# Attention scores as four 32-row products side by side, weight folds moved ahead, one pool of PSUM banks

## The chip, the cores and the metric

The kernel runs on all 8 cores of one Trainium2 chip. Each core does its own share and no core talks to another. The time of a run is the device time of the slowest core, in microseconds. The profile shows one execution, on core 1, whose first and last instructions are 170.1 us apart.

## What is computed

```python
def _L0_xattn_ref(q, k, v, in_proj_weight, in_proj_bias, out_w, out_b):
    ...
    attn = jnp.einsum('bhtd,bhsd->bhts', qh, kh) * scale
    attn = jax.nn.softmax(attn, axis=-1)
    ctx = jnp.einsum('bhts,bhsd->bhtd', attn, vh)
    ...
    return out
def _L0_ffn_ref(x, weight, aux_weight1, aux_weight2, bias):
    h = jnp.einsum('btc,cd->btd', x, weight)
    h = jnp.einsum('btc,cd->btd', h, aux_weight1)
    h = jnp.einsum('btc,cd->btd', h, aux_weight2)
    return jnp.tanh(h + bias)
x = x + _L0_xattn_ref(_layernorm(x, axis=-1), ctx_1024, ctx_1024, ...)
x = x + _L0_ffn_ref(_layernorm(x, axis=-1), ...)
```

x is 4 x 2048 x 512, the context 4 x 128 x 512, all float32; there are 16 heads of 32. A core has 1024 tokens of one batch and that batch's 128 keys.

## The kernel before, in words

A core works through 4 tiles of 256 tokens, each in two parts of 128. Every large product is made of three float32r products: each operand is split into a high part (a cast, line 272 or the ScalarE copies out of PSUM) and a low part (the difference), and high x high, high x low and low x high are added in PSUM. The three feed-forward weights are folded into one 512 x 512 matrix on the core, in two folds, before any tile needs it.

The steps of TensorE, each named with its tile and its part:

- `WH` and `W.0` are the first fold (w0 with w1, chunk by chunk as weights arrive), `W.1` the second (with w2), `K` and `KT` the keys and their transposes, `V` the values.
- `XT` transposes the normalised x of one 128-token part, `Q` makes 128 of the 512 query columns for 256 tokens.
- `S` (line 691) makes the scores of four heads for 128 tokens: two pairs of heads, for each a product with the keys' high half and one with the low half. One product holds two heads: the 128 contraction rows are the high and low halves of two heads' queries, and the moving keys are laid out with zeros so that the two heads give 256 columns side by side. There are 8 such steps a tile, and 32 in all. They alternate between two PSUM banks.
- `T` (line 704) transposes four 128 x 128 blocks of probabilities into one bank, `X` (line 717) multiplies four heads' probabilities with the values, each head in its own 32 columns of the array (line 728 carries a tile position).
- `O` is the output projection, `Z` the transposes of the second layer norm, `F` the product with the folded matrix.

Around `S`, VectorE takes the maxima of four heads (line 509), ScalarE does four exps with a sum each (line 436), VectorE the reciprocals, GpSimd the division (line 406). ScalarE casts the queries (line 459) in two instructions of 64 partitions, because the high and the low half of a pair of heads have to lie in 128 rows; VectorE makes the low halves likewise (line 532). The keys are placed into their zeroed layout by 16 casts of 32 partitions (line 286) after two memsets (line 391).

Each engine's order is written out by hand as a list of steps in `ORDER`, and the order of the loads in `LOADS`; each engine runs its list strictly in order, and semaphores make a step wait for its inputs and for its bank or buffer to come free. Banks 0 and 1 hold scores, 2 and 3 the transposed probabilities, 4 the context, and 5 to 7 go round all other products: a step waits until the step three places before it in that round has been read (`dense_banks`, line 129).

In the lists of the other engines `hi` and `lo` are the halves of a weight's chunk, `fhi` and `flo` those of a fold's quarter, `xhi`/`xlo`, `qhi`/`qlo`, `chi`/`clo`, `zhi`/`zlo` those of what `XT`, `Q`, `X` and `Z` left, `kbias`, `khi` and `klo` the keys', `xstat` and `xnorm` the first layer norm of a tile, `max`, `exp`, `rec` and `norm` the softmax, and `copy` takes a `T` out of its bank (line 348).

A weight comes as four chunks of 256 KB, a tile of x as 512 KB. Its low parts are made on VectorE or GpSimd (line 277), and a product such as `Q` waits for all four of them.

Of the kernel before, what the change touches and what calls it, by code (L numbers as in the profile page):

```python
# [31 lines left out]
P = 128  # L32
D = 512
# [777 lines left out]
```

## Time and profile before

| | us |
|---|---|
| three runs: lowest, median, highest | 172.19, 173.02, 174.22 |
| the profiled execution's own time | 171.91 |
| span of its slowest core, first to last instruction | 170.1 |
| spans of all cores | 168.0 to 170.1 |

The profiled execution's own time has 1.8 us around the span. The rows below are of core 1 of that execution, but for the first group, which is of the page (core 2, whose span is 170.1 too).

### The profile page before, as it was taken

How to read it: one execution, taken by the hardware profiler on the slowest of the kernel's cores; microseconds unless marked ns; L12 is line 12 of the kernel's file. 1: busy time of each engine (PE TensorE's matmuls, PEld its weight loads, DVE VectorE, ACT ScalarE, POOL GpSimd, SP SyncE). 2: the span in 40 equal slices, each digit the busy share in tenths (PEclk: the TensorE clock that was granted, in tenths of full speed). 3: DMA queues.
4: the chain of work that ended last, by engine and by line, in shares of the span. 5: the costliest groups of instructions: out<-in, count | busy, mean ns of one | idle time of the engine just before them, and what ended most of it. 6: DMA issues, size and time to landing. Idle time of an engine off the chain costs nothing.

```text
span 170.1 us, 3130 instructions; the slowest of 8 cores (168.0 to 170.1 us)
## 1 busy us (share of the span) xinstructions
PE 153.1 (90%) x984; PEld 127.2 (75%) x984; DVE 134.0 (79%) x261; ACT 112.7 (66%) x387; POOL 86.1 (51%) x83
## 2 busy tenths in 40 slices
PE   6849998299939998999999999999999999899990
PEld 6527785299829987888879779787897886588890
DVE  0789999999999799977687869887799597358562
ACT  4075699346846698978988998877998545211421
POOL 8459385689787673782264544433424354112300
PEclk9996999879987999999999999999999999999999
DMA  6799999970000000000000001000000100110113
GB/s 139 230 298 339 346 332 279 294 276 4 0 0 4 0 0 0 6 0 2 0 4 0 0 6 64 0 0 4 0 0 6 62 0 0 61 62 4 62 64 123
DMA packets 6784, 13.05 MB, mean 77 GB/s; under 512 B 880, under 2 KB 1136, under 8 KB 6768
## 3 DMA queue, kind: packets, MB, share of 16 engines
q1 hardware_dynamic: 6768, 12.85, 23.7%
q8 instruction: 8, 0.13, 0.3%
q14 instruction: 8, 0.07, 0.1%
HBM read 10.75 MB, written 2.10 MB: 76 GB/s over the span
## 4 chain that ended last, share of the span: by engine, by line
PE 56%; DVE 26%; issue 6%; DMA 5%; ACT 2%; SPq 1%; DVEq 1%; POOL 0%; ACTq 0%
PE ps L604 33%; PE ps L699 8%; PE ps L713 6%; PE ps L728 5%; DMA wk_raw<-in_wk_t 5%; PE ps L627 4%; DVE q L532 4%; DVE xn L293 2%; DVE w_hi L272 2%; DVE neg_max L509 2%; DVE wo_hi L272 2%; DVE w_lo L277 2%; DVE keys L286 2%; DVE w_lo L487 1%; DVE st L556 1%
## 5 line engine op out<-in xcount | busy, mean ns | idle before, releaser
L406 POOL TENSOR_TENSOR probs<-probs,rden 128x512 f32<-128x512 f32 x32 | 33.9, 1060 | 36.8 <-DVE rden L514 36.8
L436 ACT ACTIVATE probs<-ps,neg_max 128x128 f32<-128x128 f32 x128 | 45.4, 374 | 8.3 <-DVE neg_max L509 6.6
L436 ACT ACTIVATION_READ_ACCUMULATOR probs<-ps,neg_max 128x1 f32 x128 | 27.1, 211 | 0.0
L509 DVE TENSOR_REDUCE neg_max<-ps 128x4 f32<-128x512 f32 x32 | 21.6, 684 | 4.9 <-PE ps L699 4.5
L604 PE MATMUL ps<-xn_t,wq_hi 128*128 128x256 f32 x128 | 21.9, 297 | 3.6 <-POOL wq_lo L277 3.6
L699 PE MATMUL ps<-keys,q 128*128 128x256 f32 x128 | 22.4, 298 | 0.0
L604 PEld LDWEIGHTS ps<-xn_t,wq_hi 128*128 128x128 f32 x128 | 18.2, 200 | 4.8 <-issue 4.8
L699 PEld LDWEIGHTS ps<-keys,q 128*128 128x128 f32 x128 | 18.2, 193 | 2.2 <-issue 1.6
L459 ACT ACTIVATE q<-ps,b_q 64x256 fp32r<-64x256 f32 x32 | 15.1, 472 | 7.1 <-PE ps L604 5.9
L713 PE MATMUL ps<-ident,probs 128*128 128x128 f32 x128 | 19.5, 275 | 0.0
L604 PE MATMUL ps<-wo_hi,ctx_o 128*128 128x512 f32 x64 | 17.8, 399 | 0.6 <-ACT ctx_o L444 0.6
L532 DVE SCALAR_TENSOR_TENSOR q<-ps,b_q,q 64x256 fp32r<-64x256 f32 x32 | 15.5, 484 | 2.2 <-ACT q L459 1.5
L713 PEld LDWEIGHTS ps<-ident,probs 128*128 128x128 f32 x128 | 14.9, 142 | 2.2 <-issue 1.6
L604 PEld LDWEIGHTS ps<-wo_hi,ctx_o 128*128 128x128 f32 x64 | 11.4, 188 | 3.5 <-DVE work L547 1.0
L348 ACT COPY probs_t<-ps 128x512 f32<-128x512 f32 x21 | 12.3, 601 | 1.3 <-PE ps L713 1.2
L329 POOL TENSOR_TENSOR x_sb<-x_sb,b_o 128x512 f32<-128x512 f32 x8 | 10.4, 1308 | 2.9 <-DVE xn L293 2.9
L277 POOL TENSOR_TENSOR w_lo<-w_raw,w_hi 128x512 fp32r<-128x512 f32 x8 | 11.0, 1384 | 1.5 <-ACT w_hi L272 1.0
L547 DVE TENSOR_TENSOR work<-ps,b_f 128x512 f32<-128x512 f32 (+1 forms) x9 | 5.7, 631 | 7.2 <-PE ps L604 4.7
L728 PE MATMUL ps<-probs_t,vals 128*32 128x256 f32 x128 | 10.2, 390 | 1.1 <-DVE ctx_o L518 0.8
L400 POOL TENSOR_TENSOR rstd<-ve,minus_half 128x1 f32<-128x1 f32 x8 | 4.7, 584 | 12.4 <-DVE ve L577 12.4
L604 PE MATMUL ps<-xn_t,wq_lo 128*128 128x256 f32 x64 | 10.5, 288 | 0.0
L444 ACT CAST ctx_o<-ps 128x256 fp32r<-128x256 f32 x16 | 6.1, 379 | 6.7 <-PE ps L728 6.5
(108 smaller groups left out, 322.7 us busy)
## 6 DMA issues: line engine op xcount, KB each, us to landing
w_raw<-in_w SPq DMA_DIRECT2D x8, 256.0 KB, 9.8
x_sb<-in_x SPq DMA_DIRECT2D x4, 512.0 KB, 13.0
out_y<-work SPq DMA_DIRECT2D x7, 256.0 KB, 2.1
w_raw<-in_w_t SPq DMA_DIRECT2D x4, 256.0 KB, 8.7
wk_raw<-in_wk_t SPq DMA_DIRECT2D x4, 256.0 KB, 7.8
wv_raw<-in_wv_t SPq DMA_DIRECT2D x4, 256.0 KB, 9.3
wo_raw<-in_wo_t SPq DMA_DIRECT2D x4, 256.0 KB, 12.2
wq_raw<-in_wq_t SPq DMA_DIRECT2D x4, 256.0 KB, 10.0
```

Source lines behind the costliest of these rows:

```text
L277: eng.tensor_tensor(lo[w][:, part], raw[w][:, part], hi[w][:, part].bitcast(F32), ALU.subtract).then_inc(w_lo[w][k], 1)
L329: eng.tensor_tensor(x_sb[t][:, s], x_sb[t][:, s], b_o[:], ALU.add).then_inc(biased, 1)
L348: copy(probs_t[:, c % 2, 2 * pair:2 * pair + 2].rearrange("p h t -> p (h t)"), ps[:, PT_BANKS[pair]]).then_inc(copied[i], 1)
L406: nc.gpsimd.tensor_tensor(probs[:, c % 2, s], probs[:, c % 2, s], rden[:, n].unsqueeze(2).to_broadcast([P, HG, KEYS]), ALU.mult).then_inc( ...
L436: last = nc.scalar.activation(probs[:, c % 2, s, h], ps[:, SCORE_BANKS[s], h * KEYS:(h + 1) * KEYS], ACT.Exp, bias=neg_max[:, n, h:h + 1], ...
L459: last = nc.scalar.activation(q[rows, c, pair], bank("Q", t, c)[rows, 0:TOK], ACT.Identity, bias=b_q[rows, c:c + 1])
L509: nc.vector.tensor_reduce(neg_max[:, n], by_head(ps[:, SCORE_BANKS[n % SUB]]), AX.X, ALU.max, negate=True).then_inc(max_done, 1)
L532: last = nc.vector.scalar_tensor_tensor(out=q[other, c, pair], in0=bank("Q", t, c)[rows, 0:TOK], scalar=b_q[rows, c:c + 1], in1=q[rows, c, ...
L604: last = nc.tensor.matmul(dst, lhs(a, k), rhs(b, k), start=(j == 0 and k == 0), stop=(j == len(passes) - 1 and k == C - 1))
L699: last = nc.tensor.matmul(ps[:, SCORE_BANKS[s], pair * 2 * KEYS:(pair + 1) * 2 * KEYS], q[:, c, pair, s * P:(s + 1) * P], keys[:, half, pa ...
L713: last = nc.tensor.transpose(ps[:, PT_BANKS[pair], (h * SUB + s) * P:(h * SUB + s + 1) * P], probs[:, c % 2, s, 2 * pair + h], ident[:])
L728: last = nc.tensor.matmul(ps[HD * h:HD * (h + 1), CTX_BANK, 0:TOK], vals[:, f:f + HD], probs_t[:, c % 2, h], start=True, stop=True, tile_p ...
```

## The change

- A step `S` now makes eight heads for 256 tokens, half a tile. For each of the four pairs (128 query columns, 128-token part) and each of the three passes it issues four products of 32 rows and 128 columns, one for each head, at tile positions 0, 32, 64 and 96, into four different banks. That is 48 products a step, 8 steps in all. The query halves are full tiles of their own (two sets, for even and odd tiles), the keys are used as they come, and the zeroed layout, its memsets and its 16 casts are gone.
- Query casts and query low parts are one instruction of 128 partitions each instead of two of 64.
- Maxima, exps, reciprocals and divisions keep their number and size, but a unit is now one head of four (128-token part, column group) combinations, so that each reads one bank. All four units of a half wait for that half's `S`, and the next `S` waits for the exps of all four.
- `X` makes eight heads in one step and one bank, with one copy out instead of two; its probabilities are kept in two buffers.
- Banks 0 to 3 hold scores; 4 to 7 go round everything else, `T`, `X` and `V` too.
- The orders and the loads are new: w0, w1 and w2 are loaded ahead of wq, both folds come before the first `Q`, and `V` comes after the first `S`. A weight that is waited for whole has one semaphore instead of four.

```diff
-PAIRS = HG // 2
+HALVES = 2
+CH = C // HALVES
...
-UNITS = C * SUB
+SLOTS = CH * SUB
+UNITS = HALVES * HG
...
-SCORE_BANKS = (0, 1)
-PT_BANKS = (2, 3)
-CTX_BANK = 4
-DENSE_BANKS = (5, 6, 7)
-K_BANK, KT_BANK = SCORE_BANKS
-XT0_BANKS = PT_BANKS
-V_BANK, Q0_BANK = PT_BANKS
-W01_BANKS = (CTX_BANK, *DENSE_BANKS)
+SCORE_BANKS = (0, 1, 2, 3)
+POOL_BANKS = (4, 5, 6, 7)
+K_BANK, KT_BANK, *XT0_BANKS = SCORE_BANKS
+Q0_BANK = XT0_BANKS[1]
...
 LOADS = """
+wk.2 w1.0 w0.0 w1.1 w0.1 w1.2 x0 w0.2 w1.3 wk.0 w0.3 ctx wk.3 wk.1 w2.0 w2.3 w2.2 w2.1 wq.1 wq.2 wv.0 x1 bk wv.1
+wq.3 wo.3 wo.0 wq.0 wv.3 bq wv.2 x2 bf x3 bo wo.2 bv wo.1
...
     "tensor": """
+        WH.0.0 W.0.0 WH.0.1 W.0.1 WH.0.2 W.0.2 WH.0.3 W.0.3 XT.0.0 XT.0.1 K.0.0 K.0.1 K.0.2 K.0.3 W.1.0 W.1.1 W.1.2
+        W.1.3 KT.0.0 Q.0.0 Q.0.1 Q.0.2 XT.1.0 Q.0.3 S.0.0 XT.1.1 V.0.0 Q.1.0 Q.1.1 Q.1.2 S.0.1 Q.1.3 T.0.0 T.0.1
+        T.0.2 T.0.3 XT.2.0 XT.2.1 T.0.4 T.0.5 S.1.0 Q.2.0 Q.2.1 T.0.6 T.0.7 X.0.0 Q.2.2 Q.2.3 X.0.1 S.1.1 O.0.0
+        T.1.0 T.1.1 O.0.1 Z.0.0 S.2.0 T.1.2 T.1.3 T.1.4 T.1.5 F.0.0 T.1.6 T.1.7 XT.3.0 X.1.0 XT.3.1 X.1.1 S.2.1
+        Q.3.0 Q.3.1 O.1.0 O.1.1 T.2.0 T.2.1 T.2.2 S.3.0 Z.0.1 Z.1.0 Q.3.2 Q.3.3 F.0.1 T.2.3 T.2.4 T.2.5 T.2.6 F.1.0
+        T.2.7 T.3.0 X.2.0 X.2.1 S.3.1 Z.1.1 O.2.0 O.2.1 T.3.1 T.3.2 T.3.3 T.3.4 F.1.1 T.3.5 T.3.6 T.3.7 X.3.0 X.3.1
+        Z.2.0 O.3.0 O.3.1 F.2.0 Z.2.1 Z.3.0 Z.3.1 F.2.1 F.3.0 F.3.1 F.3.2
...
     "vector": """
+        lo.w1.1 hi.w0.1 lo.w0.1 hi.w1.2 xstat.0.0 lo.w0.2 lo.w1.3 hi.w0.3 xnorm.0.1 lo.w0.3 lo.wk.0 xnorm.0.0
+        lo.ctx.0 hi.wk.1 hi.w2.0 flo.0.0 lo.w2.0 lo.w2.3 lo.w2.2 lo.w2.1 flo.0.1 flo.0.2 flo.0.3 xstat.1.0 xlo.0.0
+        xlo.0.1 hi.wq.3 kbias.0.0 hi.wv.1 lo.wq.2 xnorm.1.0 xnorm.1.1 lo.wq.0 hi.wv.2 flo.1.0 flo.1.1 flo.1.2
+        flo.1.3 xstat.2.0 lo.wv.2 klo.0.0 qlo.0.0 qlo.0.1 qlo.0.2 lo.wv.3 lo.wv.0 lo.wv.1 max.0.0 max.0.1 xlo.1.0
+        xlo.1.1 max.0.2 max.0.3 qlo.0.3 xnorm.2.0 vals.0.0 rec.0.0 xstat.3.0 qlo.1.0 qlo.1.1 qlo.1.2 rec.0.1 rec.0.2
+        rec.0.3 max.0.4 max.0.5 max.0.6 max.0.7 copy.0.0 qlo.1.3 rec.0.4 rec.0.5 copy.0.1 copy.0.2 copy.0.3 lo.wo.0
...
-    order = [("W", 0, W01_BANKS.index(b)) for b in DENSE_BANKS]
+    order = [("W", 0, c) for c in range(C)]
-        if name in ("O", "Z", "F") or (name, t) == ("W", 1) or (name == "XT" and t) or (name == "Q" and (t or n)):
+        if name in ("V", "T", "X", "O", "Z", "F") or (name, t) == ("W", 1) or (name == "XT" and t) or (name == "Q" and (t or n)):
-    bank = {step: DENSE_BANKS[i % len(DENSE_BANKS)] for i, step in enumerate(order)}
-    return bank, dict(zip(order[len(DENSE_BANKS):], order))
+    bank = {step: POOL_BANKS[i % len(POOL_BANKS)] for i, step in enumerate(order)}
+    return bank, dict(zip(order[len(POOL_BANKS):], order))
...
+        q = [[sb(f"q{h}{i}", [P, C, TOK], F32R) for h in (HI, LO)] for i in range(2)]
+        probs = sb("probs", [P, UNITS, SLOTS, KEYS])
+        neg_max, den, rden = (sb(n, [P, UNITS, SLOTS]) for n in ("neg_max", "den", "rden"))
...
+                wait(act, ready["T"], UNITS, t - 1, n)
+                for i in range(SLOTS):
+                    last = nc.scalar.activation(probs[:, n, i], by_slot(ps[:, SCORE_BANKS[n % HG]])[:, i], ACT.Exp,
+                                                bias=neg_max[:, n, i:i + 1], accum_out=den[:, n, i:i + 1])
...
+                wait(act, ready["S"], HALVES, t - 2, c // CH)
+                nc.scalar.activation(q[t % 2][HI][:, c], bank("Q", t, c)[:, 0:TOK], ACT.Identity,
+                                     bias=b_q[:, c:c + 1]).then_inc(q_hi, 1)
...
+                nc.vector.scalar_tensor_tensor(out=q[t % 2][LO][:, c], in0=bank("Q", t, c)[:, 0:TOK],
+                                               scalar=b_q[:, c:c + 1], in1=q[t % 2][HI][:, c].bitcast(F32),
+                                               op0=ALU.add, op1=ALU.subtract).then_inc(q_lo, 1)
...
-            def scores(t, n):
-                c, s = divmod(n, SUB)
-                pe.wait_ge(k_placed, 2 * 2 * HG)
-                wait(pe, q_lo, C, t, c)
-
-                wait(pe, exp_done, UNITS, t if n >= SUB else t - 1, (n - SUB) % UNITS)
-                for pair in range(PAIRS):
-                    for half in (HI, LO):
-                        last = nc.tensor.matmul(ps[:, SCORE_BANKS[s], pair * 2 * KEYS:(pair + 1) * 2 * KEYS],
-                                                q[:, c, pair, s * P:(s + 1) * P], keys[:, half, pair, c],
-                                                start=(half == HI), stop=(half == LO))
+            def scores(t, half):
+                pe.wait_ge(k_lo, 1)
+                wait(pe, q_lo, C, t, CH * (half + 1) - 1)
+
+                wait(pe, exp_done, UNITS, t if half else t - 1, (half * HG - 1) % UNITS)
+                for i in range(SLOTS):
+                    c, s = divmod(i, SUB)
+                    for a, b in RHS_LOW_LAST:
+                        for h in range(HG):
+                            rows = slice(HD * h, HD * (h + 1))
+                            last = nc.tensor.matmul(by_slot(ps[:, SCORE_BANKS[h]])[:, i],
+                                                    q[t % 2][a][rows, CH * half + c, s * P:(s + 1) * P],
+                                                    keys[b][rows, CH * half + c], start=((a, b) == RHS_LOW_LAST[0]),
+                                                    stop=((a, b) == RHS_LOW_LAST[-1]), tile_position=(HD * h, 0))
                 return last
 
-            def transpose_probs(t, i):
-                c, pair = divmod(i, PAIRS)
-                wait(pe, norm_done, UNITS, t, c * SUB + SUB - 1)
-                if (t, i) == (0, 0):
-                    pe.wait_ge(vals_done, 1)
-
-                wait(pe, copied[(i - PAIRS) % len(copied)], 1, t if c else t - 1, 0)
-                for h in range(2):
-                    for s in range(SUB):
-                        last = nc.tensor.transpose(ps[:, PT_BANKS[pair], (h * SUB + s) * P:(h * SUB + s + 1) * P],
-                                                   probs[:, c % 2, s, 2 * pair + h], ident[:])
+            def transpose_probs(t, n):
+                dst = dense_bank("T", t, n)
+                wait(pe, norm_done, UNITS, t, n)
+                for i in range(SLOTS):
+                    last = nc.tensor.transpose(by_slot(dst)[:, i], probs[:, n, i], ident[:])
                 return last
 
-            def context(t, c):
+            def context(t, half):
+                dst = dense_bank("X", t, half)
                 pe.wait_ge(vals_done, 1)
-                for pair in range(PAIRS):
-                    wait(pe, copied[c * PAIRS + pair], 1, t, 0)
-
-                if t or c:
-                    wait(pe, ctx_lo, C, t if c else t - 1, (c - 1) % C)
-                else:
-                    wait(pe, fold_lo, C, 0, W01_BANKS.index(CTX_BANK))
-                for h in range(HG):
-                    f = (c * HG + h) * HD
-                    last = nc.tensor.matmul(ps[HD * h:HD * (h + 1), CTX_BANK, 0:TOK], vals[:, f:f + HD],
-                                            probs_t[:, c % 2, h], start=True, stop=True, tile_position=(0, HD * h))
+                for n in range(half * HG, (half + 1) * HG):
+                    wait(pe, copied[n], 1, t, 0)
+                for c in range(CH):
+                    for h in range(HG):
+                        f = ((CH * half + c) * HG + h) * HD
+                        last = nc.tensor.matmul(dst[HD * h:HD * (h + 1), c * TOK:(c + 1) * TOK], vals[:, f:f + HD],
+                                                probs_t[half][:, c, h], start=True, stop=True,
+                                                tile_position=(0, HD * h))
                 return last
 
```

## Rows read from the trace of the kernel before

**Rows 1.** The page's busy time of each engine: us, share of the span, instructions.
```profile
PE 153.1 (90%) x984; PEld 127.2 (75%) x984; DVE 134.0 (79%) x261; ACT 112.7 (66%) x387; POOL 86.1 (51%) x83
```

**Rows 2.** Busy time by stretch; the columns are in its first line.
```profile
core 1: us, PE busy (x) PEld busy (x) DVE busy (x) ACT busy (x) POOL busy (x), PEclk, DMA share, GB/s
...
20.00:33.40 13.40, 9.11 (x41) 6.96 (x40) 13.12 (x19) 11.11 (x19) 7.62 (x6) 1.00 0.98 309
33.40:37.50 4.10, 4.03 (x21) 4.06 (x22) 4.10 (x7) 1.35 (x3) 4.08 (x3) 0.58 0.97 310
...
50.00:80.00 30.00, 28.72 (x215) 25.92 (x216) 25.82 (x58) 23.50 (x90) 18.49 (x18) 0.94 0.01 2
...
166.20:170.10 3.90, 0.14 (x2) 0.00 (x0) 1.18 (x3) 0.79 (x2) 0.00 (x0) 1.00 0.37 134
```

**Rows 3.** The same view, one stretch: first query product to last product.
```profile
33.40:166.20 132.80, 128.61 (x884) 108.65 (x884) 105.50 (x223) 91.83 (x353) 64.85 (x62) 0.97 0.07 24
```

**Rows 4.** The chain that ended last, in order: start us, us, what.
```profile
36.33 1.20 DVE w_lo L487 x2
...
93.14 1.42 PE ps L604 x12
...
102.03 0.67 PE ps L699 x4
102.70 0.44 PE ps L713 x4
103.14 0.47 PE ps L699 x4
...
104.49 2.76 PE ps L604 x12
107.25 0.57 PE ps L728 x8
```

**Rows 5.** TensorE's instructions in order: start us, us, line, form, idle before.
```profile
33.47 0.83 PE L604 MATMUL ps<-xn_t,wq_hi 128*128 128x256 f32 x4 [3.79 <-POOL wq_lo L277]
...
50.54 0.72 PE L627 MATMUL ps<-ident,xn 128*128 128x128 f32 x4 [2.34 <-DVE xn L293]
```

**Rows 6.** TensorE's weight loads in order: the eight of one X.
```profile
86.83 0.16 PEld L728 LDWEIGHTS ps<-probs_t,vals 128*32 128x32 f32 x8 [0.17 <-issue]
```

**Rows 7.** Instructions by line and form: count, busy us, mean ns, idle before.
```profile
L509 DVE TENSOR_REDUCE neg_max<-ps 128x4 f32<-128x512 f32 x32 | 21.6, 684 | 5.3 <-PE ps L699 4.7
...
L699 PEld LDWEIGHTS ps<-keys,q 128*128 128x128 f32 x128 | 18.2, 193 | 2.2 <-issue 1.6
...
L532 DVE SCALAR_TENSOR_TENSOR q<-ps,b_q,q 64x256 fp32r<-64x256 f32 x32 | 15.5, 483 | 2.2 <-ACT q L459 1.5
...
L459 ACT ACTIVATE q<-ps,b_q 64x256 fp32r<-64x256 f32 x32 | 15.1, 471 | 7.4 <-PE ps L604 6.2 <-issue 1.0
...
L518 DVE TENSOR_TENSOR ctx_o<-ps,ctx_o 128x256 fp32r<-128x256 f32 x16 | 6.7, 419 | 1.1 <-ACT ctx_o L444 0.8
...
L286 DVE CAST keys<-keys 32x512 fp32r<-32x512 f32 x8 | 5.8, 724 | 0.2
...
L272 DVE CAST w_hi<-w_raw 128x512 fp32r<-128x512 f32 x4 | 5.3, 1325 | 5.1 <-DMA w_raw<-in_w 5.1
...
L728 PEld LDWEIGHTS ps<-probs_t,vals 128*32 128x32 f32 x128 | 2.6, 107 | 4.4 <-issue 3.9
...
L272 DVE CAST wq_hi<-wq_raw 128x512 fp32r<-128x512 f32 x2 | 0.8, 421 | 0.0
```

**Rows 8.** ScalarE's instructions in order, idle before and what ended it.
```profile
10.30 0.62 ACT L270 CAST ctx_t_hi<-ctx_raw 128x512 fp32r<-128x512 f32 x1 [0.54 <-DMA ctx_raw<-in_ctx_t]
...
18.47 0.62 ACT L272 CAST wv_hi<-wv_raw 128x512 fp32r<-128x512 f32 x1 [1.54 <-DMA wv_raw<-in_wv_t]
...
41.14 0.37 ACT L436 ACTIVATE probs<-ps,neg_max 128x128 f32<-128x128 f32 x1 [0.62 <-DVE neg_max L509]
...
42.53 0.95 ACT L459 ACTIVATE q<-ps,b_q 64x256 fp32r<-64x256 f32 x2
```

More of the change, by code:

```diff
@@ L110 @@
+        arg.3.1 res2.3.0 arg.3.2 res2.3.2
 """,
     "gpsimd": """
[L112 to L115 removed]
@@ L240, in build @@
         biased = sem("biased")
-        out_done = [sem(f"out_done{s}") for s in range(SUB)]
+        out_done = [sem(f"out_done{n}") for n in range(SUB + 1)]
         y_done, arg_done, tanh_done = sem("y_done"), sem("arg_done"), sem("tanh_done")
@@ L254, in build @@
             "F": lambda eng, t, n: wait(eng, arg_done, SUB, t, n), "W": lambda eng, j, c: wait(eng, fold_lo, C, j, c),
+            "V": lambda eng, *_: eng.wait_ge(vals_done, 1), "T": lambda eng, t, n: wait(eng, copied[n], 1, t, 0),
+            "X": lambda eng, t, half: wait(eng, ctx_lo, HALVES, t, half),
         }
@@ L340, in result, with ctx_half, copy_probs_t @@
             wait(eng, tanh_done, SUB, t, n)
-            eng.tensor_tensor(work[:, s, cols], work[:, s, cols], x_sb[t][:, s, cols], ALU.add).then_inc(out_done[s], 1)
-        def copy_probs_t(eng, copy, t, i):
-            c, pair = divmod(i, PAIRS)
-            wait(eng, ready["T"], C * PAIRS, t, i)
-            wait(eng, ready["X"], C, t if c >= 2 else t - 1, (c - 2) % C)
-            copy(probs_t[:, c % 2, 2 * pair:2 * pair + 2].rearrange("p h t -> p (h t)"),
-                 ps[:, PT_BANKS[pair]]).then_inc(copied[i], 1)
+            eng.tensor_tensor(work[:, s, cols], work[:, s, cols], x_sb[t][:, s, cols], ALU.add).then_inc(out_done[n], 1)
+        def ctx_half(part, half):
+            return ctx_o[part][:, CH * half:CH * (half + 1)].rearrange("p c t -> p (c t)")
+        def copy_probs_t(eng, copy, t, n):
+            half, h = divmod(n, HG)
+            wait(eng, ready["T"], UNITS, t, n)
+            wait(eng, ready["X"], HALVES, t - 1, half)
+            copy(probs_t[half][:, :, h], bank("T", t, n).rearrange("p (c t) -> p c t", c=CH)).then_inc(copied[n], 1)
         block = ctx.enter_context(nc.Block())
@@ L546, in tanh_argument @@
                 store_done(dve, t, s)
-                nc.vector.tensor_tensor(work[:, s, cols], bank("F", t, n)[:, 0:cols.stop - cols.start], b_f[:, cols],
-                                        ALU.add).then_inc(arg_done, 1)
+                nc.vector.tensor_tensor(work[:, s, cols], bank("F", t, n)[:, 0:cols.stop - cols.start],
+                                        b_f[:, cols], ALU.add).then_inc(arg_done, 1)
             def statistics_x(t, _):
@@ L621, in wait_weight @@
             def wait_weight(w):
-                for landed in w_lo[w]:
-                    pe.wait_ge(landed, 1)
+                pe.wait_ge(whole_lo[w], C)
             def transposes(dst, src):
@@ L645, in values @@
             def values(*_):
-                wait(pe, xn_lo, SUB, 0, 0)
+                dst = dense_bank("V", 0, 0)
                 pe.wait_ge(w_lo["ctx"][0], 1)
                 wait_weight("wv")
-                return product(ps[:, V_BANK], weight("ctx"), weight("wv"))
+                return product(dst, weight("ctx"), weight("wv"))
             def fold_chunk(k, passes):
```

186 lines of the change are left out of this document (64 added, 122 removed).

## The prediction

> **What bounds the kernel now.** I began with the busy times: TensorE is busy for 90% of the span, VectorE 79%, ScalarE 66% [rows 1]. A mean over stages says little, so I cut the span into stretches [rows 2]. Until 33.4 us the kernel lives on its loads: the DMA engines are 98% busy, VectorE works 13.12 of the 13.4 us from 20.0, and TensorE only 9.11. From 33.4, where the first `Q` starts, to 166.2, where the last product ends, TensorE is busy 128.6 of 132.8 us [rows 3]. In that stretch the chain that ended last runs through TensorE nearly without a break, and gives the full-speed price of each step [rows 4]: `Q` 1.42 us, `S` 0.47, `T` 0.44, `X` 0.57, a product of twelve 512-column parts (`O`, `F`, `V`, one quarter of `W.1`) 2.76. After the last product 3.9 us are left for the end. TensorE's own waits are few: 3.79 us for the low half of wq, at the end of the load stage, and 2.34 us for the normalised x of tile 1 [rows 5]. So the time is: when the first `Q` can start, plus the work that TensorE then still has, plus its waits, plus 3.9.
>
> **The work left after the first Q.** Of the 128.6 us, 1.7 are lost at a mean granted clock of 0.58 (0.42 of 4.1 us) and 1.8 at 0.94 (0.06 of 30 us) [rows 2]; 125.1 are left at full speed. `W.1` was in there and moves ahead of it: 4 x 2.76 = 11.0 off. `V` moves in: 2.75 on. `X` leaves eight of its sixteen changes to tiled work: an `S` that follows an `X` takes 0.67 instead of 0.47 [rows 4], so 8 x 0.2 = 1.6 off. That gives 115.3, if a burst of scores costs what it replaces.
>
> **The scores.** Before, half a tile has four `S` of 0.47, 1.88 us. After, it is 48 products of 32 rows and 128 columns, that is 12 groups of four that may run side by side, and 0.2 for the change to tiled work and back. No row shows a product in 32 rows. From below: today's product takes 117 ns (0.47 over four) for 256 columns, and four side by side at half the columns could take 59 ns: 0.9 us a burst. From above: four one after another at 117 ns are 468 a group: 5.8 us a burst. The nearest row for running side by side is `X`, whose eight weight loads lie within 0.16 us [rows 6] although each takes 107 ns [rows 7]: four column tiles load and run together. The nearest row for size is today's `S`, with the same 128 columns of weights, at 117 ns. I take 117 and a fifth more for the waits between a group's loads and its products: 140 ns, 12 x 0.14 + 0.2 = 1.88 us, just what is replaced. The bounds over eight bursts are -7.8 and +31.4 us.
>
> The Trainium skill, "TensorE: Matmul & The Clock Gate", section "Measured speedup vs the span model", has four row tiles of 512 columns at 3.07 times the speed of one after another; with this trace's 117 ns that would be 152 ns a group and 1.2 us more in all, an estimate that no row here can confirm, as none is tiled by rows.
>
> **What comes off the other engines.** VectorE's 32 query instructions of 483 ns become 16 of about 419 (its 128x256 form), 8.8 us less; its eight key casts go, 5.8 us; ScalarE's 32 of 471 become 16, some 8 us [rows 7]. From 33.4 on TensorE's work covers all of that, so I count it as nothing there; without that cover it would be at most the 8.8 us. The key casts lay in VectorE's full stretch before the first `Q`, and there they count, in the start below. Steps of unchanged size (maxima, exps, divisions, transposes) cost what they did.
>
> **The new wait.** A burst needs all four exp units of the half before it. Its chain is the burst 1.9, a maximum 0.69 [rows 7], four units of 1.39 (from 41.14 to 42.53 us) [rows 8] and 0.3 for hand-overs: 8.4 us. TensorE has 115.3 / 8 = 14.4 us of work a half, so the wait is covered by the products between the bursts, with 6 us to spare, most of which ScalarE's copies and casts take up. Queued behind a waiting `S` is everything on TensorE. The cover is thin in the first tile: after `S.0.1` come only one `Q`, six `T` and two `XT` (0.44 each), 4.9 us, and I count 2.3 us of waiting there. Another 1.0 before `S.0.0`, whose second query low half stands in VectorE's list behind the low halves of the fold, the statistics of tile 2, a low half of wv and the keys' low half. After 2.34 idle us before 50.54 the clock fell once [rows 2, 5]; I count one such fall, 1.8, and 1.0 for the rest. Together 6.1 us.
>
> **The start.** The loads go in list order. The sixth 256-KB unit of the old list had landed at 10.30, the fifteenth at 18.47, 0.91 us each [rows 8]; later at 309 GB/s 0.85 each [rows 2]. So w2 (its last chunk is the 19th unit now) is there at 21.9 and wq (30th) at 31.2. VectorE decides instead: after x0 (eighth unit, 12.1) its list has sixteen steps up to the last low half of w2. Twelve are of 0.6 (two in 1.20) [rows 4], three are casts of 0.42 or, at other times, 1.33 [rows 7], and the statistics I put at 2 us, an estimate from their several instructions: ready at 22.6 to 25.3. `W.1` then starts at about 25.5, while TensorE has been through `W.0` and `K`, and ends at 36.5; `KT` 0.44; the first `Q` at 37.0, 3.6 us later than now. The low halves of wq are made by 34 to 37 in the same list. If VectorE is slower, the start slips us for us: the late end is 41.
>
> **The sum.** 37.0 + 115.3 + 6.1 + 3.9 = 162.3 us of span, against 170.1. With the 1.8 around it 164.1, against the profiled execution's own 171.91. The median of the runs, 173.02, lies 1.1 above that execution; I add the same: 165.2 us.
>
> **The rivals.**
>
> *Loads in the open.* If a group of four cannot load its weights under the group before it, each group has a load of 193 ns [rows 7] and four starts of 8 ns ((160 - 107) / 7) [rows 6, 7] in front: 225 ns, 2.9 us a burst, 8.2 more in all: 173.4 us. For it: 384 loads instead of 128, each of as many columns, and products of half the columns to hide them under. Against: today's `S` hides its loads.
>
> *One after another.* The four row tiles do not run side by side: 48 x 117 ns + 0.2 = 5.8 us a burst, 31.4 more: 196.6 us, clearly slower. The change turns into a loss by this mechanism from 221 ns a group on (140, and 7.8 us over 96 groups). For it: no row of this kernel shows row tiles at work, and the count of products triples. Against: the loads of `X`. By the section "LDWEIGHTS (loading the stationary operand)" of the same page a load takes as long for 32 rows as for 128, 107 ns by its formula; 48 of them in a row would be 5.1 us a burst, and the sum 191 us by it.
>
> *The bank chain or the start is late.* All four banks turn over together, so a queue order that misses its place by 2 us does so at every burst: five later bursts make 10 us, 175 us. Or the first `Q` starts at 41: 169. For it: VectorE's list is strictly ordered and was 98% busy before the first `Q`; in the first half of tile 3 ScalarE has some 4.5 us of casts, copies and a tanh between its exps, which brings the chain to 12.9 of the 14.4 us. Against: no half reaches 14.4 by this sum.
>
> **How the numbers follow.** Forecast, 165.2 us, 0.54. Loads in the open, 173.4, 0.18. One after another, 196.6, 0.10. Chain or start late, 169 to 177, 0.18. About 1% (1.7 us) is what a measurement of this kernel can tell from no change. Faster by more: all of the forecast, 0.04 of the second case and 0.06 of the last, 0.64. Within 1%: 0.08 and 0.07, 0.15. Slower: 0.06, 0.05 and the 0.10, 0.21. The range is 158 (groups at 59 ns) to 178 us (loads in the open and a start 4 us late); it leaves out only the 0.10 and the tail of the lower bound. The forecast's own range is 159 to 171.
>
> **What would show it.** Right: `W.1` done by 37 us, the first `Q` near 37; a burst of scores of about 1.9 us, with weight loads of four heads starting within some 30 ns; no TensorE wait over 1 us after 65 us. Wrong: bursts of 3 us or more; TensorE idle before several bursts with exps named as the releaser; a first `Q` after 40.

## The result and the profile after

The median fell from 173.12 us (172.19 to 174.22, four runs) to 157.48 us (156.72 to 158.32, four runs): a ratio of 0.9095, 95% interval 0.9024 to 0.9167. The direction was forecast and the size was not: 165.2 us was given, and 157.48 lies half a microsecond below the low end of the range. The profiled execution took 158.32 us, with a span of 156.5 us on core 3, the slowest. All rows of after are of that core. In several of the experiments some runs had some of their cores at a lower clock throughout; those runs are left out of the times given, and where no run was free of it, the spans of the other cores stand for the kernel.

The busy times of the page come first, as in [rows 1]:

```profile
PE 145.7 (93%) x1240; PEld 122.8 (78%) x1240; DVE 113.6 (73%) x239; ACT 93.4 (60%) x349; POOL 77.6 (50%) x77
```

VectorE has 20.4 us less to do, ScalarE 19.3, TensorE only 7.4. The stretches, cut at the first `Q` and at the last product as in [rows 2, 3], show where the 13.6 us of span came from (columns as in [rows 2]):

```profile
24.00:36.90 12.90, 12.36 (x57) 9.91 (x56) 10.97 (x22) 5.87 (x12) 3.43 (x3) 1.00 0.97 308
36.90:152.10 115.20, 113.34 (x1107) 96.24 (x1105) 89.83 (x195) 77.94 (x322) 63.87 (x59) 1.00 0.05 17
152.10:156.50 4.40, 0.00 (x1) 0.00 (x0) 0.96 (x3) 0.47 (x2) 0.72 (x1) 0.99 0.40 119
```

The middle stretch was 132.8 us [rows 3] and is 115.2 now, 17.6 less. The first `Q` comes 3.5 us later, and the tail is 0.5 longer. Inside the middle stretch TensorE was idle for 4.2 us and is idle for 1.9; its mean clock was 0.97 and is 1.00 (on this core). TensorE's instructions in order show the steps that the forecast named:

```profile
25.55 1.17 PE L576 MATMUL ps<-w_hi 128*128 128x512 f32 x4 [0.54 <-DVE w_lo L273]
...
36.55 0.60 PE L598 MATMUL ps<-ident,keys_full 128*128 128x128 f32 x4
36.91 0.72 PE L576 MATMUL ps<-xn_t,wq_hi 128*128 128x256 f32 x4
...
43.18 1.56 PE L671 MATMUL ps<-keys,q 32*128 32x128 f32 x48
44.67 0.66 PE L598 MATMUL ps<-ident,xn 128*128 128x128 f32 x4
...
52.48 1.56 PE L671 MATMUL ps<-keys,q 32*128 32x128 f32 x48
53.97 0.74 PE L576 MATMUL ps<-xn_t,wq_hi 128*128 128x256 f32 x4
...
57.62 0.66 PE L681 MATMUL ps<-ident,probs 128*128 128x128 f32 x4 [0.66 <-DVE q L507]
...
58.94 0.66 PE L598 MATMUL ps<-ident,xn 128*128 128x128 f32 x4 [0.22 <-DVE probs_t L339]
...
61.05 1.56 PE L671 MATMUL ps<-keys,q 32*128 32x128 f32 x48 [0.26 <-ACT probs L419]
...
118.91 0.63 PE L598 MATMUL ps<-ident,work 128*128 128x128 f32 x4 [0.41 <-DVE work L310]
```

`W.1` runs from 25.55 to 36.55, the first `Q` starts at 36.91. A burst of scores holds TensorE for 1.49 us, from 43.18 to the next step's start at 44.67. Where before there was a wait of 2.34 us for the normalised x [rows 5], the longest one after the first `Q` is now 0.66 us, and the longest after 65 us is 0.41. The new wait, for the exps of the half before (0.26 us in front of 61.05), decides at one burst of eight. Instructions by line and form, as in [rows 7]:

```profile
L487 DVE TENSOR_REDUCE neg_max<-ps 128x4 f32<-128x512 f32 x32 | 20.5, 679 | 1.0 <-PE ps L671 1.0
...
L576 PEld LDWEIGHTS ps<-xn_t,wq_hi 128*128 128x128 f32 x128 | 16.8, 188 | 0.7 <-DVE q L507 0.4
...
L671 PE MATMUL ps<-keys,q 32*128 32x128 f32 x384 | 12.5, 274 | 0.3 <-ACT probs L419 0.3
...
L671 PEld LDWEIGHTS ps<-keys,q 32*128 32x128 f32 x384 | 11.4, 186 | 2.3 <-issue 2.0
...
L440 ACT ACTIVATE q<-ps,b_q 128x256 fp32r<-128x256 f32 x16 | 7.7, 508 | 5.3 <-issue 2.8 <-PE ps L576 2.5
L507 DVE SCALAR_TENSOR_TENSOR q<-ps,b_q,q 128x256 fp32r<-128x256 f32 x16 | 7.1, 475 | 2.3 <-ACT q L440 2.2
```

A score product is listed with 274 ns and its load with 186. The busy column shows that they overlap: 384 products are busy for 12.5 us together. The weight loads of one burst, all 48 and then the first four alone, against the eight of an `X` in [rows 6]:

```profile
43.18 1.42 PEld L671 LDWEIGHTS ps<-keys,q 32*128 32x128 f32 x48
```

```profile
43.18 0.19 PEld L671 LDWEIGHTS ps<-keys,q 32*128 32x128 f32 x4
```

Four loads of some 186 ns lie within 0.19 us, so they start within some 10 ns of each other (the forecast's sign was 30). The loads of four row tiles run at once, and 48 of them take 1.42 us, 30 ns each.

### The profile page after: what moved, and what is told of

Read it like the earlier page. It is cut to its first block, busy times and chain, and to the rows that moved or that the text cites. A ratio compares the mean times of both kernels' runs of the same rounds, so it can differ in the third digit from the quotient of the medians.

```text
span 156.5 us, 3485 instructions; the slowest of 8 cores (154.2 to 156.5 us)
## 1 busy us (share of the span) xinstructions
PE 145.7 (93%) x1240; PEld 122.8 (78%) x1240; DVE 113.6 (73%) x239; ACT 93.4 (60%) x349; POOL 77.6 (50%) x77
## 4 chain that ended last, share of the span: by engine, by line
PE 43%; ACT 6%; POOL 4%; DVE 3%; issue 2%; DMA 2%; DVEq 0%; POOLq 0%
PE ps L576 28%; PE ps L671 5%; PE ps L681 5%; ACT probs L419 4%; PE ps L692 4%; POOL x_sb L316 2%; PE ps L598 2%; DMA out_y<-work 2%; POOL work L328 1%; DVE ctx_o L496 1%; POOL probs L393 1%; DVE zn_t_lo L513 0%; DVE neg_max L487 0%; DVEq L545 0%; ACT ctx_o L427 0%
## 5 line engine op out<-in xcount | busy, mean ns | idle before, releaser
L393 POOL TENSOR_TENSOR probs<-probs,rden 128x512 f32<-128x512 f32 x32 | 33.4, 1061 | 22.4 <-DVE rden L492 22.3
L419 ACT ACTIVATION_READ_ACCUMULATOR probs<-ps,neg_max 128x1 f32 x128 | 32.0, 250 | 0.0
L681 PE MATMUL ps<-ident,probs 128*128 128x128 f32 x128 | 16.4, 275 | 0.7 <-DVE q L507 0.7
L339 ACT COPY probs_t<-ps 128x512 f32<-128x512 f32 x14 | 8.0, 615 | 10.5 <-PE ps L681 10.4
L671 PEld LDWEIGHTS ps<-keys,q 32*128 32x128 f32 x384 | 11.4, 186 | 2.3 <-issue 2.0
L671 PE MATMUL ps<-keys,q 32*128 32x128 f32 x384 | 12.5, 274 | 0.3 <-ACT probs L419 0.3
L273 DVE TENSOR_TENSOR w_lo<-w_raw,w_hi 128x512 fp32r<-128x512 f32 x9 | 6.6, 757 | 8.4 <-ACT w_hi L268 8.4
L339 DVE COPY probs_t<-ps 128x512 f32<-128x512 f32 x18 | 11.9, 677 | 0.3 <-PE ps L681 0.2
L440 ACT ACTIVATE q<-ps,b_q 128x256 fp32r<-128x256 f32 x16 | 7.7, 508 | 5.3 <-issue 2.8
L446 ACT CAST zn_t_hi<-ps 128x512 fp32r<-128x512 f32 x6 | 3.6, 618 | 9.7 <-PE ps L598 9.7
L451 ACT ACTIVATE work<-work 128x512 f32<-128x512 f32 (+1 forms) x9 | 5.5, 610 | 6.3 <-DVE work L521 6.3
## 6 DMA issues: line engine op xcount, KB each, us to landing
wo_raw<-in_wo_t SPq DMA_DIRECT2D x4, 256.0 KB, 12.9
```

The lines of the kernel that those rows point to most:

```text
L273: eng.tensor_tensor(lo[w][:, part], raw[w][:, part], hi[w][:, part].bitcast(F32), ALU.subtract).then_inc(whole_lo[w] if w in WHOLE else w_ ...
L339: copy(probs_t[half][:, :, h], bank("T", t, n).rearrange("p (c t) -> p c t", c=CH)).then_inc(copied[n], 1)
L393: nc.gpsimd.tensor_tensor(probs[:, n], probs[:, n], rden[:, n].unsqueeze(2).to_broadcast([P, SLOTS, KEYS]), ALU.mult).then_inc(norm_done, 1)
L419: last = nc.scalar.activation(probs[:, n, i], by_slot(ps[:, SCORE_BANKS[n % HG]])[:, i], ACT.Exp, bias=neg_max[:, n, i:i + 1], accum_out=d ...
L440: nc.scalar.activation(q[t % 2][HI][:, c], bank("Q", t, c)[:, 0:TOK], ACT.Identity, bias=b_q[:, c:c + 1]).then_inc(q_hi, 1)
L671: last = nc.tensor.matmul(by_slot(ps[:, SCORE_BANKS[h]])[:, i], q[t % 2][a][rows, CH * half + c, s * P:(s + 1) * P], keys[b][rows, CH * ha ...
```

## The experiments

Each kernel is one edit away from the changed kernel, but for the second, which is an edit of the kernel before. Span means that of a core; the changed kernel's cores have 154.2 to 156.5 us.

**1. The second fold back behind the first scores.** In the orders of TensorE, ScalarE and VectorE, `W.1` and its casts go back behind the first scores, about where the kernel before had them.

```diff
-... K.0.3 W.1.0 W.1.1 W.1.2 W.1.3 KT.0.0 ...
-S.0.0 XT.1.1 V.0.0 Q.1.0 Q.1.1 Q.1.2 S.0.1 Q.1.3 ... S.1.0 Q.2.0
+... K.0.3 KT.0.0 ...
+S.0.0 XT.1.1 W.1.0 V.0.0 W.1.1 Q.1.0 Q.1.1 Q.1.2 S.0.1 W.1.2 Q.1.3 ... S.1.0 W.1.3 Q.2.0
```

> The changed kernel with the four steps W.1 put back behind the first scores (after XT.1.1, V, S.0.1 and S.1.0), with their casts and low halves; loads and all else as changed. Theory (TensorE is the bound from the first query product on, and the fold's 11.0 us were moved into the load stage): the first query product comes 2 to 4 us earlier, 11.0 us of products are added behind it, so 7 to 9 us slower than the changed kernel, about 165 us. Rival (the fold's place is worth little, the gain comes from the scores and from what left the other engines): within 2 us of the changed kernel, 157 to 160 us.

Measured: spans of 165.2 to 166.7 us on die 1 (cores 4 to 7), against 154.2 to 155.2 there with the changed kernel, so about 11 us more, above the theory's 7 to 9. TensorE on core 5, and its stretches:

```profile
30.73 1.12 PE L598 MATMUL ps<-ident,keys_full 128*128 128x128 f32 x4 [6.11 <-DVE keys_full L471]
34.06 1.19 PE L576 MATMUL ps<-xn_t,wq_hi 128*128 128x256 f32 x4 [2.21 <-DVE wq_lo L273]
```

```profile
24.00:33.00 9.00, 1.73 (x7) 0.91 (x5) 8.89 (x18) 4.93 (x10) 3.39 (x3) 0.82 0.97 293
33.00:45.00 12.00, 10.94 (x105) 10.78 (x106) 7.75 (x17) 3.37 (x7) 2.34 (x2) 0.71 0.40 125
```

The first `Q` starts only 1.7 us earlier than on core 5 of the changed kernel (34.06 against 35.74). TensorE waits 6.11 us for the keys' bias and 2.21 for the low half of wq, both made by VectorE, which works 8.89 of the 9 us before 33. TensorE works 1.73 of them, and then goes through the first products at a mean clock of 0.71. Ahead of the first `Q`, where TensorE would idle, the fold costs those 1.7 us; behind it, its full 11.0 and a slower start.

**2. The kernel before with the folds early, and nothing else.** w2 is loaded ahead of wv and wq, and `W.1` stands behind `W.0.3`, ahead of `V` and the first `Q`; its casts and low halves move up in the other engines' lists.

```diff
-w0.2 w1.3 wv.3 wv.2 wv.0 wo.0 wq.1 wq.3 wq.2 wq.0 w2.0 w2.2 bv wo.2 bq w2.3 x3 w2.1 bo
+w0.2 w1.3 w2.0 w2.3 w2.2 w2.1 wv.3 wv.2 wv.0 wo.0 wq.1 wq.3 wq.2 wq.0 bv wo.2 bq x3 bo
-W.0.3 V.0.0 Q.0.0
+W.0.3 W.1.0 W.1.1 W.1.2 W.1.3 V.0.0 Q.0.0
```

> The kernel before with w2 loaded ahead of wv and wq and the four steps W.1 ahead of V and the first query product; scores, keys and banks as before. Theory: 11.0 us of products leave the stage in which TensorE is the bound, but VectorE's list, full with key casts, brings the first query product 5 to 8 us later: 3 to 6 us faster than before, 167 to 170 us. Rival (the fold's place is worth little, or the old start has no room for it): no faster than before, 173 us or more.

Measured: 178.84, 179.48 and 179.51 us, a ratio of 1.041 (1.0366 to 1.0454), and spans of 174.4 to 177.1: longer by some 7 us. TensorE on core 0:

```profile
39.19 1.20 PE L604 MATMUL ps<-w_hi 128*128 128x512 f32 x4 [2.43 <-DVE wf_lo L487]
...
46.38 0.64 PE L604 MATMUL ps<-xn_t,wq_hi 128*128 128x256 f32 x4
```

The last quarter of `W.1` waits for a fold's low half in the round of three banks, and VectorE makes placed keys and casts of wv and wq between the fold's low halves. The first `Q` starts at 46.38, 12.9 us later than before [rows 5]. Behind it TensorE is busy for 10.6 us less (118.0 on core 0), but idle for 4.7 us more (8.9 against 4.2, with one wait of 3.7 us for the normalised x): as I read it, the fold's quarters had filled waits there. So only 5.9 us of the 12.9 come back. In the old structure, in this order, the early fold is a loss; whether another order would make it pay wasn't tried.

**3. The four heads one after another.** In each group of 12 products, all three passes of one head come before the next head's, so that neighbouring products share their row tile.

```diff
-for a, b in RHS_LOW_LAST:
-    for h in range(HG):
+for h in range(HG):
+    for a, b in RHS_LOW_LAST:
```

> The changed kernel with the loops over heads and passes exchanged, so that the three products of one head, in one row tile, follow each other, and then the next head. Theory (the changed burst of 1.49 us is short because four row tiles load and run at once): in turn a product takes 105 to 117 ns, a burst 5.0 to 5.6 us, 28 to 33 us slower, 186 to 190 us. Rival (the order does not matter, products of different row tiles overlap anyway within the queue, or the wait is covered by the other engines): under 8 us slower.

Measured: 157.38 us, and spans of 154.1 to 156.0 on six cores of the profiled run, as the changed kernel. On core 0 a burst holds TensorE for 1.52 us:

```profile
43.04 1.58 PE L671 MATMUL ps<-keys,q 32*128 32x128 f32 x48
44.56 0.66 PE L598 MATMUL ps<-ident,xn 128*128 128x128 f32 x4
```

My theory, that only neighbouring products run side by side, fell. The rival came out: in the two orders tried, the order of the products within a burst makes no difference.

**4. Every group of scores twice.** The twelve products of each of the four combinations are issued two times.

```diff
-for i in range(SLOTS):
+for i in [n for n in range(SLOTS) for _ in range(2)]:
```

> The changed kernel with every group of score products issued twice, 96 products a burst instead of 48, the second set over the first. Theory (TensorE is the bound, each group costs its 111 ns): 12 x 0.111 x 8 = 10.7 us slower, 168 us. Rival (the chain of maxima and exps, or the other engines, set the time, with spare TensorE time around the bursts): 0 to 4 us slower.

Measured: 167.64 and 167.91 us, spans of 163.5 to 165.8, about 10 us more, as the theory had it. On core 3:

```profile
43.58 2.90 PE L671 MATMUL ps<-keys,q 32*128 32x128 f32 x96
```

The burst is busy for 2.90 us in place of 1.56, so eight of them add 10.7. What TensorE gets more to do, the time gets longer: TensorE is the bound.

**5. All heads in the first row tile.** Every product takes rows 0 to 31 at tile position 0; the scores of the other three heads of a group are not computed.

```diff
-rows = slice(HD * h, HD * (h + 1))
+rows = slice(0, HD)
-tile_position=(HD * h, 0)
+tile_position=(0, 0)
```

> The changed kernel with all 48 products of a burst in the first row tile: every head takes the rows of the first head of its group, so the scores of the other three are not computed. Count, columns, banks and order stay. Theory (a row tile takes about 112 ns for one load and product, and the burst is short because four row tiles do that at once): 48 x 0.112 = 5.4 us a burst instead of 1.49, 31 us slower, about 188 us. Rival (the queue hides loads and products of one row tile too, or the time is not TensorE's): under 10 us slower.

Measured: 232.61 to 238.95 us in six runs, with a mean clock of 0.72 to 0.88 on every core of each. The spans of the profiled run are 212.2 to 232.0. TensorE on core 3, whose span is the shortest, and its stretches:

```profile
42.64 7.88 PE L671 MATMUL ps<-keys,q 32*128 32x128 f32 x48
50.45 1.11 PE L598 MATMUL ps<-ident,xn 128*128 128x128 f32 x4
...
60.50 5.57 PE L671 MATMUL ps<-keys,q 32*128 32x128 f32 x48
66.00 1.22 PE L576 MATMUL ps<-xn_t,wq_hi 128*128 128x256 f32 x4
```

```profile
42.60:50.50 7.90, 7.90 (x50) 7.74 (x49) 2.05 (x4) 0.95 (x2) 0.27 (x1) 0.69 0.01 3
50.50:56.00 5.50, 5.50 (x17) 4.49 (x17) 4.53 (x8) 4.40 (x24) 2.08 (x1) 0.52 0.00 0
```

The first burst takes 7.81 us, 163 ns a product. In it the granted clock is 0.69, so 112 ns a product at full speed (7.81 x 0.69 / 48). The second has a granted clock of 1.00 and takes 5.50 us, 115 ns a product. That is the price which the theory gave. The rest of the loss, 25 of 56 us on this core, is the clock, which the theory left out: from the first `Q` to the last product (36.37 to 208.39) TensorE idles for 0.7 us only, and its 171.3 busy us have a mean clock of 0.83, a loss of some 29. The clock falls in the first burst and behind the second, though TensorE doesn't pause, and the `V` behind the first runs at 0.52. A group of four in four row tiles takes 1.49 / 12 = 124 ns, changes to tiled work included: four run for little more than the price of one.

**6. The sixteen key casts back.** They write a tile that nobody reads, and `S` waits for them; the two memsets are back too. The scores still use the plain keys.

```diff
-pe.wait_ge(k_lo, 1)
+pe.wait_ge(k_placed, 2 * 2 * HG)
-klo.0.0 qlo.0.0
+klo.0.0 kpl.0.7 kpl.0.1 kpl.0.2 kpl.0.4 kpl.0.6 kpl.0.0 kph.0.3 kph.0.0 qlo.0.0
-qhi.0.3 xhi.1.0
+qhi.0.3 kph.0.6 kph.0.2 kph.0.4 kph.0.1 kpl.0.5 kpl.0.3 kph.0.7 kph.0.5 xhi.1.0
```

> The changed kernel with the 16 casts of the keys' halves put back, into a tile that no product reads, 8 on VectorE between the keys' low half and the first query low half, 8 on ScalarE behind the queries of tile 0; the first scores wait for all 16. Theory (TensorE is the bound from the first query product on, and what delays the first scores is not made up): 8 casts of 0.42 to 0.72 us on VectorE, 3 to 6 us slower, 160 to 164 us. Rival (the first scores have slack, later steps absorb it): within 1.5 us of the changed kernel.

Measured: spans of 164.0 to 164.5 on cores 2, 3, 6 and 7, some 9 us more. TensorE on core 2:

```profile
48.76 2.83 PE L687 MATMUL ps<-keys,q 32*128 32x128 f32 x48 [5.74 <-ACT placed L283]
51.52 1.11 PE L614 MATMUL ps<-ident,xn 128*128 128x128 f32 x4
52.28 1.92 PE L592 MATMUL ps<-wv_hi,ctx_t_hi 128*128 128x512 f32 x4
```

The loss is above the theory's 3 to 6 us; the wait alone, 5.7, lies within, though it ends on ScalarE's casts and not on VectorE's, from which the theory took its price. The theory left out what follows the wait: the granted clock is 0.51 from 47 to 54 us, the burst takes 2.83 us in place of 1.56 and the first third of `V` 1.92 in place of 1.17. This wait cost its own length and more.

**7. Query casts and low parts in halves of 64 partitions again.** On both engines 32 instructions in place of 16.

```diff
-nc.vector.scalar_tensor_tensor(out=q[t % 2][LO][:, c], ...).then_inc(q_lo, 1)
+for rows in (slice(0, P // 2), slice(P // 2, P)):
+    last = nc.vector.scalar_tensor_tensor(out=q[t % 2][LO][rows, c], ...)
+last.then_inc(q_lo, 1)
```

(ScalarE's cast likewise.)

> The changed kernel with each query cast and each query low part in two instructions of 64 partitions, as before. Theory (covered by TensorE's work): 0 to 1.5 us slower, 157 to 159 us. Rival (ScalarE's and VectorE's shorter lists are a part of the gain): 4 us slower or more.

Measured: the fastest run 168.5 us, spans of 164.3 to 166.5, some 10 us more. The theory, which was the prediction's "I count it as nothing there", fell.

**8. and 9. Halves on VectorE alone, and on ScalarE alone.** One half each of the edit above.

> The changed kernel with only VectorE's query low parts back in two instructions of 64 partitions each (32 of about 481 ns where there were 16 of 475, so VectorE has 8.3 us more in its list); ScalarE's casts stay whole. The run with both halved cost 10 us. Theory: VectorE's list carries it, because the waits that grew there (products for q's low half 1.2, scores for it 1.0, transposes behind it 2.1, context low halves 1.4) all end on VectorE: spans of 162 to 165 us, 8 to 10 above the changed kernel's 154.2 to 156.5. Rival: it is the sum of both lists, each half of it: spans of 159 to 161. Second rival: ScalarE's casts carry it, as the low half is made from what ScalarE has cast: spans below 157.

> The changed kernel with only ScalarE's query casts back in two instructions of 64 partitions each (32 of about 471 ns where there were 16 of 508, so ScalarE has 7 us more in its list); VectorE's low parts stay whole. Theory, VectorE's list carries the cost: spans of 155 to 157 us, at most 1.5 above the changed kernel's. Rival, half each: 159 to 161. Second rival, ScalarE carries it: 162 to 165.

Measured: with VectorE's halves 167.45 and 168.31 us and, in the second of these, spans of 163.1 to 166.3; with ScalarE's 163.21 and 163.55 us, ratio to the kernel before 0.9418 (0.9313 to 0.9522), and spans of 158.2 to 161.4. VectorE's 16 additional instructions cost about 9 us, ScalarE's between 4 and 5, and both together 10. The first theory holds for VectorE and misses for ScalarE, where the rival's 159 to 161 came out; so the two shares don't add. The stretch from first `Q` to last product on core 3, for the kernels 7, 8 and 9 in this order (the changed kernel's is above):

```profile
36.92:162.75 125.83, 117.37 (x1107) 98.35 (x1105) 99.15 (x211) 86.70 (x338) 64.51 (x60) 0.97 0.04 15
```

```profile
37.13:160.81 123.68, 115.52 (x1107) 97.19 (x1104) 99.86 (x211) 78.23 (x322) 64.51 (x60) 0.99 0.05 16
```

```profile
36.46:155.70 119.24, 114.81 (x1107) 97.49 (x1105) 89.78 (x195) 86.61 (x338) 64.26 (x60) 0.99 0.05 19
```

Stretch less TensorE's busy time is its idle time: 8.5, 8.2 and 4.4 us, against 1.9. TensorE is also busy for 4.0, 2.2 and 1.5 us longer, at mean clocks of 0.97 and 0.99. With VectorE's halves TensorE's waits on core 3 end on VectorE's products, or on GpSimd's division behind them:

```profile
PE ps L683 <- DVE q L508: 2.0, 3, 1.3
...
PE ps L683 <- POOL probs L393: 1.4, 3, 0.8
...
PE ps L673 <- DVE q L508: 1.0, 1, 1.0
PE ps L578 <- DVE ctx_o L496: 1.0, 1, 1.0
```

No single wait is longer than 1.3 us. VectorE has 99.9 us of work in 123.7 and is idle for a fifth of the time, so it isn't short of time as a whole. My reading is that its list is in order: a step that has to wait holds up the steps behind it, and TensorE waits for one of those. No run here changes VectorE's order to show it.

**10. Scores with 256 moving columns.** Each product takes two column groups of keys where it took one, and so computes other sums than the scores.

```diff
-by_slot(ps[:, SCORE_BANKS[h]])[:, i], ... keys[b][rows, CH * half + c]
+by_slot(ps[:, SCORE_BANKS[h]])[:, min(i, SLOTS - 2):min(i, SLOTS - 2) + 2], ... keys[b][rows, CH * half:CH * half + 2]
```

> The changed kernel with 256 moving columns in each score product instead of 128 (the keys of two column groups, so the scores hold wrong sums besides); loads, count and order stay. Theory (in one row tile the load and the product of 128 columns follow each other, some 55 ns each, which makes the 112 ns of a group): 53 ns more a group, 96 groups, 5.1 us slower, 162 to 163 us. Rival (a group's 112 ns are the load alone and the product lies under it): 0 to 1 us slower.

Measured: 157.70, 157.71 and 158.45 us, ratio to the kernel before 0.9138 (0.907 to 0.9206), spans of 154.0 to 155.9: no change. The burst on core 3 holds TensorE for 1.61 us:

```profile
42.14 1.68 PE L671 MATMUL ps<-keys,q 32*128 32x256 f32 x48
43.75 0.66 PE L598 MATMUL ps<-ident,xn 128*128 128x128 f32 x4
```

Twice the columns cost 0.12 us a burst, so from 128 to 256 the moving columns don't set the price of a group. The theory of a load and a product in series fell. What does set the price isn't shown: the 128 weight columns of a load are the same in every run.

**11. Three banks for all else.** The round has banks 5 to 7; bank 4 serves only the first quarter of `W.0`.

```diff
-POOL_BANKS = (4, 5, 6, 7)
+POOL_BANKS = (5, 6, 7)
-order = [("W", 0, c) for c in range(C)]
+order = [("W", 0, c) for c in range(1, C)]
+bank_of["W", 0, 0] = 4
```

> The changed kernel with the round of all products but scores cut from four banks to three (5 to 7); bank 4 serves only the first quarter of W.0. Every transposed block, context, value and dense product then waits for the reading of the step three places before it instead of four. Theory: the fourth bank hides a copy or a cast of 0.6 us plus its hand-over behind each of some 70 products of the round, and where two short steps follow each other (T after T at 0.66 us) three banks no longer do: 3 to 6 us more, spans of 158 to 162, with waits of T, X and O on VectorE's and ScalarE's reads spread through the span. Rival: two products ahead are enough, as three banks were before, and the readers are not late: spans below 157, no such waits above 1 us in all.

Measured: 184.85 to 186.16 us in five runs, spans of 178.9 to 183.8 in the profiled one. The direction is the theory's, the size is some four times its upper end. Core 3, the stretch from first `Q` to last product, and TensorE's largest waits:

```profile
39.70:175.13 135.43, 122.75 (x1107) 101.35 (x1105) 88.92 (x192) 78.39 (x322) 64.25 (x60) 0.95 0.04 13
```

```profile
PE ps L577 <- DVE wf_lo L466: 3.2, 1, 3.2
PE ps L577 <- DVE q L508: 2.8, 2, 2.5
...
PE ps L693 <- DVE ctx_o L497: 1.8, 1, 1.8
```

Against the changed kernel the first `Q` comes 2.8 us later (the 3.2 us wait; the kernel of experiment 2 has one of 2.43 in the same place), TensorE is idle for 10.8 us more and busy for 9.4 us more, most of that at a clock of 0.95, and the tail is 0.6 shorter: 22.4 us, the difference of the spans. The orders were written for four banks. What an order made for three would reach wasn't tried.

## Why the prediction missed its range

Two terms of the sum were mis-sized, the waits by 4.2 us and the bursts of scores by 3.1, and the step from one execution to the median by 1.9. Of the mechanism, three things held: the fold fits into the load stage, the four heads run side by side, and TensorE bounds the rest. The reason for counting the other engines' shorter lists as nothing did not hold (below).

**The start came out on time, in part by luck.** `W.1` runs from 25.55 to 36.55 (forecast 25.5 to 36.5), the first `Q` starts at 36.91 (37.0). The limit named for it, VectorE's last low half of w2, is what ended the 0.54 us of waiting in front of `W.1`. But it was done at 25.4, the late end of the forecast's 22.6 to 25.3, for another reason: the casts took 0.42 us and not 1.33, and VectorE waited 3.0 us in between, 2.00 of them for ScalarE's copy of the first fold, which the forecast didn't have. The forecast also counted the 2 KB of bk as a 256-KB unit; wv's chunk at 18.47 is the fourteenth, which makes 1.02 us a unit. Nothing hung on that.

**The work behind it was 2.0 us too high, in one term 3.1.** The step that failed is "I take 117 and a fifth more for the waits between a group's loads and its products: 140 ns". A burst took 1.49 us where 1.88 was forecast, eight of them 3.1 us less. There are no such waits: the loads of four row tiles run together and under the products of other row tiles, in both orders tried (experiment 3), and 128 more columns are hidden too (experiment 10). Without the fifth the term would have been 12 x 0.117 + 0.2 = 1.60 us, a tenth of a microsecond off.

The rest of TensorE's work was 1.1 us longer than forecast. Counted from start to start at full speed, without idle time, the transposes `T` and `XT` take 19.3 us, before 16.5; the `X` take 7.7, before 9.2. Of the steps that the sum left alone, no other moved by more than 0.3. Before, most `T` and `XT` stood alone between products (the `T` at 102.54 takes 0.36 us up to the `S` at 102.90); now they stand in rows (the four from 81.47 to 83.19 take 0.43 each) or ahead of an `X` (the `XT` at 86.93 takes 0.53). That their place is the cause isn't tested by a run of its own.

The Trainium skill, "TensorE: Matmul & The Clock Gate", section "Measured speedup vs the span model", with 3.07 times for four row tiles of 512 columns, would have made it 152 ns a group, an estimate from 117 ns a product. This trace doesn't agree for 128 columns: 124 ns a group, against 115 for one product alone (experiment 5), is 3.7 times. By the Trainium skill, same page, section "LDWEIGHTS (loading the stationary operand)", a load of 32 rows takes as long as one of 128. Here the trace agrees, 186 and 188 ns in the listing above, but the 5.1 us a burst that the prediction drew from it came out as 1.49, as loads of different row tiles overlap.

**The waits were 4.2 us too high, the largest miss.** The step that failed is the list of four that makes "Together 6.1 us"; the stretch has 1.9. The 1.0 before `S.0.0` is not there. The 2.3 after `S.0.1` are 1.14 (0.66, 0.22 and 0.26). By the forecast's own terms that wait was 8.4 - 1.9 - 4.9 = 1.6 us; the other 0.7 have no reason given. The chain of burst, maximum and exps took 8.57 us, from 52.48 to 61.05. Its part behind the burst was 7.1 us, where 6.5 was forecast, and its cover was mis-sized: "4.9 us" of products between the bursts were 5.9 (61.05 - 53.97 - 1.14). The fall of the clock, 1.8 us, was carried over from the kernel before, where it followed a wait of 2.34 us [rows 5]; no wait of the changed kernel behind the first `Q` is as long as a third of that, and its clock stays at 1.00. The rest, 1.0, is 0.7, no wait of it over 0.41.

**The tail and the median.** The tail was 4.4 us and not 3.9. The step "lies 1.1 above that execution; I add the same" failed by 1.9 us: the profiled execution of after is the slowest of its four, 0.84 above the median. What is a fact of one draw was carried over as if it belonged to the kernel.

**The sum of these.** -0.1 for the start, -3.1 for the bursts, +1.1 for the rest of the work, -4.2 for the waits, +0.5 for the tail: -5.8, from 162.3 to 156.5 us of span. With 1.9 for the median it is 7.7, from 165.2 to 157.5.

**"I count it as nothing there" holds for the sum and fails as a reason.** TensorE was idle for so little because the lists of the other engines are shorter. Put the query halves back and 10 us come back (experiment 7), the key casts, behind the first `Q` in that run, 9 (experiment 6). The prediction bounded the halves with 8.8 us "without that cover", and the cover turned out to be nearly gone: VectorE's halves alone cost about 9 of the 10 (experiment 8).

**The rivals.** "Loads in the open" had 225 ns a group and "One after another" 468; measured were 124. What the second describes is experiment 5, where it costs more than its 31.4 us as the clock falls too. The chain held up one burst, by 0.26 us; the start was on time.

**The range** took its low end, 158, from groups at 59 ns alone and kept all 6.1 us of waits. By its own sum that end is 157.4 (165.2 - 7.8), so it was rounded inwards; the measured 157.48 lies just inside 157.4, but by shorter waits and not by groups at 59 ns. The waits needed a lower bound of their own: at nothing they alone take the forecast to 159.1.

**The gain is not the sum of its parts.** Undoing one thing costs 11 us (fold), 9 (key casts), 10 (query halves) and 22 (fourth bank, with orders made for four). That is more than three times the 15.6 us which the whole change gains, and the fold's move in the old kernel, in the one order tried, is a loss of 4%. I read this so: each part is worth its price only while the others keep TensorE from waiting. No version tried here beats the changed kernel.

## What to carry to other kernels

When one engine is busy for 98% of a stretch, an instruction taken off another engine is not free of value: price it by putting it back. Here 16 more VectorE instructions cost 9 us, most of it in waits of TensorE of 1.3 us at most, and one wait of 5.7 us cost 9. Products of few contraction rows can be put side by side in row tiles at nearly the price of one, so full-height tiles for the other engines can be bought with three times the matmuls. A move that gains in one structure should be tried alone in the other before the gain is put down to it.

## What the hardware showed that I had not expected

- Products in four row tiles overlapped in both orders of issue tried: a burst of 48 took 1.49 us with heads alternating and 1.52 with each head's three passes together. Its price barely depended on the columns: 1.61 us with 256 in place of 128.
- The granted clock has 1.00 for 2.4 GHz, and its other level, 1.2 GHz, is half of that. Without a pause, a run of 48 products in one row tile only brought the granted clock down to a mean of 0.69 over 7.9 us, and the full-height products behind it ran at 0.52, nearly all of it the lower level. The next such burst ran at 1.00 throughout, and the clock fell behind it. In four row tiles it stayed at 1.00 from the first `Q` to the last product.
- After 5.7 us of idling, a burst took 2.83 us in place of 1.56 and the first third of `V` behind it 1.92 in place of 1.17, at a granted clock of 0.51.
